# Scan input by two row halves of TensorE, with a mid-block state, and a two-level accumulating DMA

## The diff under test

The 64 steps of a block are put on the rows as two halves of 32 steps, each with its own starting state: rows 0 to 15 the state at the block's start, rows 32 to 63 the first 32 steps, rows 64 to 95 the last 32, rows 96 to 111 the state in the middle of the block. A unit's `v` becomes four matmuls of 64 rows and 256 columns, two (one of each row half, to different PSUM banks) before a semaphore and two behind it. The state in the middle of a block comes from one more matmul a block and one more copy on ScalarE. `mv` shrinks from 16 x 64 to 16 x 33 columns on 128 rows. The accumulating DMAs stop at 4 states and the identity matmuls add 4 instead of 2. The product for delta uses 32 rows at two places. In the experts, the lists of tokens are made one expert ahead instead of three, the first expert's transposes wait for its gathers pair by pair, and the last norm's statistics run one group ahead.

```diff
-LEFT = 2
+LEFT = 4
 def ut_copy(b): ...
-                    rows = BT if b == 0 and starts_layer(c) else BT + N
-                    act.activation(ut[q][b][0:rows, :], flat[j % 2][0:rows, :], ACT.Copy
-                                   ).then_inc(s["proj_read"], 1)
+                        i = act.activation(ut[q][b][0:KU, :], flat[j % 2][0:KU, :], ACT.Copy)
+                    if b:
+                        i = act.activation(ut[q][b - 1][MID_ROW:MID_ROW + N, :], flat[j % 2][MID_ROW:MID_ROW + N, :],
+                                           ACT.Copy)
+                    i.then_inc(s["proj_read"], 1)
 def dt_proj(g, c):
-                    for e in range(2):
-                        m = (2 * i + e) * P
-                        mm = pe.matmul(pp[slot][:, e, :], w_dt[:, m:m + P], dbc[:],
+                for e in range(2):
+                    for i in range(2):
+                        m, r = (2 * i + e) * P, i * DT_ROW
+                        mm = pe.matmul(pp[slots_[i]][:, e, :].rearrange("p (b t) -> p b t", b=NB), w_dt[r:r + ROWS, m:m + P], dbc[r:r + ROWS, :, TIME_ROW:KU],
                                        start=True, stop=True)
 def u_block(b): ...
-                        mm = pe.matmul(flat[slot][BT:BT + N, :], mv[from_q][from_b][:, :, BT - 1],
+                        mm = pe.matmul(flat[slot][0:N, :], mv[from_q][from_b][:, :, HT],
                                        ut[from_q][from_b][:], start=True, stop=True)
+                        if b:
+                            mm = pe.matmul(flat[slot][MID_ROW:MID_ROW + N, :], mv[q][b - 1][0:SPAN, :, HT - 1],
+                                           ut[q][b - 1][0:SPAN, :], start=True, stop=True)
+            def mid_state(g, c):
+                q, slot = c % 2, job_u(0, c, NB - 1) % 2
+                pe.wait_ge(s["moving_done"], NB * (g + 1))
+                pe.wait_ge(s["proj_read"], job_u(g, c, NB - 1) + 1)
+                take_waits(pe, s["waited_pe"])
+                pe.matmul(flat[slot][MID_ROW:MID_ROW + N, :], mv[q][NB - 1][0:SPAN, :, HT - 1],
+                          ut[q][NB - 1][0:SPAN, :], start=True, stop=True).then_inc(s["mid_done"], 1)
 def v_unit(g, c, u): ...
-                for h in range(N // HN):
-                    if c or u >= 2:
-                        pe.wait_ge(s["scan_done"], 2 * NU * g + 2 * u - 3 + h)
-                    mm = pe.matmul(pv[u % 2][:, h * HN:(h + 1) * HN, :], ut[q][b][:, et * P:(et + 1) * P],
-                                   mv[q][b][:, h * HN:(h + 1) * HN, :], start=True, stop=True)
-                mm.then_inc(s["v_done"], 1)
+                if c or u >= 2:
+                    pe.wait_ge(s["scan_done"], 2 * NU * g + 2 * u - 2)
+                def part(k, h):
+                    rows, to = slice(k * SPAN, (k + 1) * SPAN), slice(h * HN, (h + 1) * HN)
+                    return pe.matmul(pv[u % 2][:, to, k * HT:(k + 1) * HT], ut[q][b][rows, et * P:(et + 1) * P],
+                                     mv[q][b][rows, to, 0:HT], start=True, stop=True)
+                part(0, 0)
+                part(1, 1).then_inc(s["v_half_done"], 1)
+                pe.wait_ge(s["v_half_done"], NU * g + u + 1)
+                part(0, 1)
+                part(1, 0).then_inc(s["v_done"], 1)
 def n_sum(et): ...
-                    pe.wait_ge(s["eighths_added"], 16 * (ET * g + et + 1))
+                    pe.wait_ge(s["quarters_added"], 16 * (ET * g + et + 1))
                     for n in range(LEFT):
                         mm = pe.matmul(pY[:, 0:TC], ident[:], da[et][:, :, n, :], start=False,
                                        stop=(n == LEFT - 1), skip_group_check=True)
@@ GpSimd: three levels of accumulating DMA become two
-            items = [(1, "back", add_eighths(2)),
-                     (3, "back", add_quarters(3)),
-                     (5, "back", add_eighths(3)),
+            items = [(3, "back", add_quarters(3)),
                      (7, "own", add_quarters(0)),
-                     (9, "own", add_eighths(0)),
                      (11, "own", add_quarters(1)),
-                     (13, "own", add_eighths(1)),
                      (15, "own", add_quarters(2))]
@@ experts, TensorE
             make_list(0)
-            make_list(1)
             for e in range(NX):
                 hidden(e)
-                if e == 0:
-                    make_list(2)
-                    make_list(3)
-                elif e + 3 < NX:
-                    make_list(e + 3)
+                if e + 1 < NX:
+                    make_list(e + 1)
                 result(e)
```

More of the change, by code:

```diff
@@ L45 @@
 TJ = TC // P
-KV = BT + 64
+HT = BT // 2
+SPAN = P // 2
+TIME_ROW, MID_ROW = 32, 96
+KU = TIME_ROW + BT
+EDGE = HT + 1
 HN = 8
@@ L49 @@
 DBC = 96
-B_ROW, C_ROW = 32, 64
+B_ROW, DT_ROW, C_ROW = 32, 64, 80
+PAD = 32
+ROWS = 32
 U_FLOOR = 2.0 ** -80
 JOBS = 14
-LEFT = 2
+LEFT = 4
 P_NORM = 0
@@ L152, in build_mamba @@
         ident = sb("ident", [P, P])
-        tri = sb("tri", [BT, BT])
+        tri = sb("tri", [P, EDGE])
         zcol = sb("zcol", [P, 1])
@@ L161, in build_mamba @@
         xnT = [sb(f"xnT{q}", [P, DK, TC]) for q in range(2)]
-        tmp1 = sb("tmp1", [P, ET * TC])
-        t1 = tmp1[:, :].rearrange("p (e t) -> p e t", e=ET)
+        tmp1 = sb("tmp1", [P, PAD + ET * TC])
+        t1 = tmp1[:, PAD:PAD + ET * TC].rearrange("p (e t) -> p e t", e=ET)
         tmp3 = sb("tmp3", [P, ET * (TC + TAPS - 1)])
@@ L172, in build_mamba @@
         dl = [sb(f"dl{q}", [P, ET, TC]) for q in range(2)]
-        dbc = sb("dbc", [DBC, TC])
-        mv = [[sb(f"mv{q}{b}", [KV, N, BT]) for b in range(NB)] for q in range(2)]
-        ut = [[sb(f"ut{q}{b}", [KV, E]) for b in range(NB)] for q in range(2)]
+        dbc = sb("dbc", [DBC, NB, P])
+        mv = [[sb(f"mv{q}{b}", [P, N, EDGE]) for b in range(NB)] for q in range(2)]
+        ut = [[sb(f"ut{q}{b}", [P, E]) for b in range(NB)] for q in range(2)]
         da = [sb(f"da{e}", [P, NB, N, BT]) for e in range(ET)]
@@ L380, in prologue @@
                 act.wait_ge(s["zeroed"], 1)
+                act.wait_ge(s["ident_loaded"], 16 * (1 + NL))
+                act.wait_ge(s["padded"], 2 * NB + 2)
+                for to in (0, MID_ROW):
+                    act.activation(dbc[B_ROW:B_ROW + N, :, to:to + N],
+                                   ident[B_ROW:B_ROW + N, B_ROW:B_ROW + N].rearrange("p (o n) -> p o n", o=1
+                                                                               ).broadcast_to([N, NB, N]),
+                                   ACT.Copy).then_inc(s["one_set"], 1)
             def set_diag(l):
@@ L505, in dbc_copy @@
                     act.wait_ge(s["c_stored"], 16 * g)
[L506 removed]
+                act.activation(dbc[:, :, TIME_ROW:KU], flat[job_xp(0) % 2][0:DBC, 0:TC].rearrange(
+                    "p (b t) -> p b t", b=NB), ACT.Copy).then_inc(s["proj_read"], 1)
             def softplus_in(g, c):
@@ L538, in f, with mid_copy @@
                     act.wait_ge(s["proj_done"], job_u(g, c, b) + 1)
-                    rows = BT if b == 0 and starts_layer(c) else BT + N
-                    act.activation(ut[q][b][0:rows, :], flat[j % 2][0:rows, :], ACT.Copy
-                                   ).then_inc(s["proj_read"], 1)
-                return f
+                    if b == 0 and starts_layer(c):
+                        act.activation(ut[q][b][TIME_ROW:SPAN, :], flat[j % 2][TIME_ROW:SPAN, :], ACT.Copy)
+                        i = act.activation(ut[q][b][SPAN:KU, :], flat[j % 2][SPAN:KU, :], ACT.Copy)
+                    else:
+                        i = act.activation(ut[q][b][0:KU, :], flat[j % 2][0:KU, :], ACT.Copy)
[3 more added lines that the diff above has]
+                    i.then_inc(s["proj_read"], 1)
+                return f
+            def mid_copy(g, c):
+                q, j = c % 2, job_u(0, c, NB - 1)
+                act.wait_ge(s["mid_done"], g + 1)
+                act.activation(ut[q][NB - 1][MID_ROW:MID_ROW + N, :], flat[j % 2][MID_ROW:MID_ROW + N, :], ACT.Copy
+                               ).then_inc(s["mid_read"], 1)
             def exps(et, n0, n1):
@@ L582, in front @@
                     ut_copy(b)(0, 0)
+                mid_copy(0, 0)
                 for f in (xnT_scale, halo_front, xb_copy(0), xb_copy(1), halo_keep, conv_out(0)):
@@ L618, in _ @@
                      ("own", seed(1)),
-                     ("front", exps(0, 10, N)),
+                     ("front", exps(0, 10, 13)),
+                     ("front", mid_copy),
+                     ("front", exps(0, 13, N)),
                      ("pre", conv_out(0))]
@@ L670, in f @@
                     if i == 0:
+                        if c == 1:
+                            pe.wait_ge(s["mid_read"], 1)
                         pe.wait_ge(s["proj_read"], job_xt(g, c) + 1)
@@ L684, in f @@
                         ring(job_conv(g, c, i), 2 + slot)
+                        if i == 1 and c >= 2:
+                            pe.wait_ge(s["mid_read"], g)
```

(112 more changed lines are left out.)

30 lines of the change are left out of this document (9 added, 21 removed).

## What the kernel has to compute

```python
dA = jnp.exp(delta[..., None] * -jnp.exp(a_log))
mi = ALPHA * delta[..., None] * Bm[:, :, None, :] * xb[..., None]
def scan_fn(carry, inp):
    h, v = carry
    dA_t, mi_t, C_t = inp
    v = BETA * v + mi_t          # BETA = 0.6
    h = dA_t * h + v
    y_t = jnp.einsum('ben,bn->be', h, C_t)
    return ((h, v), y_t)
```

## Where the time went without the edit

| what | before |
|---|---|
| time, median of 3 | 2654.08 us (2652.47 to 2656.54) |
| profiled execution | 2656.64 us, span 2654.8 us |
| TensorE busy (matmul) | 2302.3 us, 87% |
| VectorE busy | 1989.9 us, 75% |
| GpSimd busy | 1921.3 us, 72% |
| ScalarE busy | 1710.9 us, 64% |
| mean DMA share, span 500 to 1000 us | 0.88 |

### Profiler output for the unedited kernel

How to read it: one execution, slowest core, us unless ns; L and a number is a source line. 1 busy time by engine, 2 the same in 40 slices (tenths; PEclk the granted TensorE clock), 3 DMA queues, 4 the chain that set the end, 5 groups by cost and what they waited for, 6 DMA issues and landing times. The chain is left out here.

```text
span 2654.8 us, 30769 instructions
## 1 busy us (share of the span) xinstructions
PE 2302.3 (87%) x8040; PEld 1378.0 (52%) x8040; DVE 1989.9 (75%) x3026; ACT 1710.9 (64%) x3950; POOL 1921.3 (72%) x1045
## 2 busy tenths in 40 slices
PE   6999999999999998999999999999999856239994
PEld 4455555555555555555555555555555436126662
DVE  1888888888888887888888888888888863762212
ACT  5777777777777777777777777777777624012223
POOL 1788888888888887888888888888888870036772
PEclk8999999999999999999999999999999875569997
DMA  5688888888888888889888888888888886214555
GB/s 171 113 158 157 154 157 156 156 155 156 157 154 157 154 159 153 159 157 165 156 157 157 155 157 155 156 156 155 156 155 155 151 135 210 90 32 95 98 103 149
DMA packets 294721, 390.23 MB, mean 147 GB/s; under 512 B 16864, under 2 KB 206560, under 8 KB 294560
## 3 DMA queue, kind: packets, MB, share of 16 engines
q0 software_dynamic: 215760, 257.98, 63.1%
q1 hardware_dynamic: 77280, 130.65, 15.2%
q10 hardware_dynamic: 1584, 0.54, 0.1%
HBM read 124.36 MB, written 34.08 MB: 60 GB/s over the span
## 5 line engine op out<-in xcount | busy, mean ns | idle before, releaser
L1039 POOL TENSOR_TENSOR da<-da,cb 128x1024 f32<-128x1024 f32 x512 | 1385.9, 2707 | 310.5 <-DVE first L942 183.1
L937 DVE TENSOR_TENSOR_SCAN da<-da,pv 128x512 f32<-128x512 f32 x1024 | 1193.9, 1207 | 17.7
L767 PE MATMUL pv<-mv,ut 128*128 128x512 f32 x2048 | 1020.1, 621 | 115.9 <-DVE da L937 115.9
L555 ACT ACTIVATE da<-dl,rate 128x256 f32<-128x256 f32 x2048 | 845.8, 495 | 34.9 <-PE pY L778 30.4
L767 PEld LDWEIGHTS pv<-mv,ut 128*128 128x128 f32 x2048 | 377.0, 194 | 510.2 <-DVE da L937 264.8
L931 DVE TENSOR_TENSOR pv<-pv,first 128x16 f32<-128x16 f32 x512 | 90.2, 176 | 246.0 <-PE pv L767 238.0
L662 PE MATMUL pp<-xnT,w_in 128*128 128x256 f32 x1024 | 253.5, 393 | 2.8 <-ACT xnT L448 2.8
L662 PEld LDWEIGHTS pp<-xnT,w_in 128*128 128x128 f32 x1024 | 205.9, 201 | 94.4 <-issue 68.0
L688 PE MATMUL pp<-tmp,wdiag 128*128 128x256 f32 x1024 | 239.6, 382 | 0.0
L1070 POOL DMA_DIRECT2D da<-da x128 | 214.6, 1677 | 30.3 <-DMA da<-da 29.3
L688 PEld LDWEIGHTS pp<-tmp,wdiag 128*128 128x128 f32 x1024 | 191.7, 190 | 76.9 <-issue 54.7
(11 more groups left out here) (153 smaller groups left out, 2625.6 us busy)
## 6 DMA issues: line engine op xcount, KB each, us to landing
da<-da POOLq DMA_DIRECT2D x128, 1024.0 KB, 8.5
cb<-c_rows SPq DMA_DIRECT2D x128, 512.0 KB, 5.9
da<-da POOLq DMA_DIRECT2D x128, 512.0 KB, 6.0
da<-da POOLq DMA_DIRECT2D x128, 256.0 KB, 6.9
xo<-seq SPq DMA_DIRECT2D x32, 256.0 KB, 4.4
seq<-xo SPq DMA_DIRECT2D x32, 256.0 KB, 2.2
w<-in_w SPq DMA_DIRECT2D x16, 512.0 KB, 5.5
x_in<-seq SPq DMA_DIRECT2D x31, 256.0 KB, 2.8
```

The lines of the kernel that those rows point to most:

```text
L555: ins_ = act.activation(da[et][:, :, n, :], dl[q][:, et, :].rearrange("p (b t) -> p b t", b=NB), ACT.Exp, scale=rate[c // NC][:, et, n:n + 1])
L767: mm = pe.matmul(pv[u % 2][:, h * HN:(h + 1) * HN, :], ut[q][b][:, et * P:(et + 1) * P], mv[q][b][:, h * HN:(h + 1) * HN, :], start=True, ...
L937: dve.tensor_tensor_scan(a[:, to], a[:, to], v[:, to], 0.0, ALU.mult, ALU.add).then_inc(s["scan_done"], 1)
L1039: pool.tensor_tensor(h, h, cb[:, b, :], ALU.mult).then_inc(s["p_done"], 1)
```

## Measured

Slower: a run takes 5.1% more time than it did.

The change made the kernel slower: 2791.7 us (median of 4 runs, 2786.01 to 2792.21) against 2655.31 us on the same chip, a ratio of 1.0507 with a 95% interval of 1.0485 to 1.0528. Faster had been forecast, 2578 us.

A forecast was written before the change was run, and what follows sets the result against it. TensorE was taken to bound the Mamba loop; 10.8 us saved less 4.4 and 4.2 us added nets about 2.2 us a chunk, 70 us in 32 chunks. With 6 us from the experts, 2654 - 70 - 6 = about 2578 us, range 2480 to 2760 us.

The forecast's parts named there:

- TensorE bounds the loop: Mamba loop: TensorE busy 61.0 of 65.0 us a chunk, with VectorE's scans waiting for its v product.
- the saving on the v product: Mamba loop, TensorE: v product from 31.6 to 20.8 us a chunk, 10.8 us off.
- The old v product: Mamba loop, TensorE: 64 records of 0.494 us, 31.6 us a chunk.
- The new v product: Mamba loop, TensorE: eight 256-column records a unit, 1.1 us side by side plus 0.2 us emptying, 1.3 us.
- the mid-block states: Mamba loop, TensorE: four added a chunk, eight records of 0.52 us, 4.2 us more.
- The sums: Mamba loop, TensorE: eight more sum matmuls, 16 records, 4.4 us more a chunk.
- The strongest way to the other side: v product: strictly ordered fp32 records save 2 us against 8.6 us added, ending near 2860 us; slower overall had chance 0.34.
- The semaphore between the two pairs: Inside each unit's v product: empties TensorE's pipeline once, put at 0.2 us.
- GpSimd's relief: Mamba loop: GpSimd loses its third DMA start, 6.5 us a chunk, off the path.
- The experts: Expert part: lists 2 and 3 leave the place between expert 0's two products, about 6 us off.

## Looking back

### Why the prediction was wrong

The main cause of the loss is added TensorE work. Time in the loop is counted in chunks of 256 steps, a chunk in 16 units; a unit's input for VectorE's scan is the v product. The change adds 7.9 us of matmuls a chunk to TensorE: four products for the state in the middle of a block, 3.9 us, and eight more matmuls in the sums over states, which held 5.2 us and now hold 9.2 us. They stand largely in the units in which VectorE waits for TensorE, and they lengthen the chunk by 6.0 us (64.8 us with both undone, 70.9 us with them). The rest of the change in the loop gives back only 1.1 us (65.9 us before, 64.8 us). With the mid-block states taken out the kernel took 2660 us instead of 2792 us; with the sums undone 2720 us; with both 2610 us, less than the 2655 us of before. The kernels without mid-block states leave out what the second half of each block starts from, so they show what the states cost and cannot replace the change.

- That TensorE bounds the loop was right in units 0 to 5 and 12 to 15 of a chunk, and wrong in units 6 to 11. There VectorE works nearly without a gap, as it also makes the next chunk's step sizes, and these units took 26.7 to 26.9 us in every kernel. The prediction took one bound for the whole chunk from shares of busy time (61 of 65 us), and so counted a saving for all 16 units.
- The step that failed is the saving on the v product, put at 10.8 us a chunk. With the added work taken out, the rest of the change saved 1.1 us a chunk, and 0.67 us of that is the product for delta, which the prediction did not count: it fell from 1.73 to 1.06 us in unit 5, and unit 5 from 5.17 to 4.39 us. By difference, about 0.4 us is left for the split v product.
- The old v product was mis-sized. It was put at 31.6 us a chunk from busy time per record (0.494 us). A record is shown as lasting into the next one, so a product is busy for 1.88 us where the next group starts after 1.72 us, and busy time holds half-clock stretches besides. From start to start at full clock the 16 products take 27.5 us.
- The new v product was put at 1.3 us and takes 1.40 us, close by luck: its columns were put at 1.1 us, where four pairs at 0.216 us are 0.86 us; the emptying at the semaphore was put at 0.2 us and costs 0.34 us; the change of rows, left out, adds 0.2 us. So a unit saves 0.32 us, 5.1 us a chunk, half of what was forecast, before the next point and the units in which nothing waits for it.
- What was left out: going between 64 and 128 rows. At each change the last pass before it and the first pass behind it take 0.31 to 0.32 us where 0.216 us is usual, about 0.1 us more each. Half of this falls on the neighbours: a group of full-row matmuls between two split products takes 0.2 us longer than before, 3.66 us for 3.46 us of convolution at full clock, which leaves 0.12 us of the 0.32 us. The Trainium skill, TensorEngine Tiling (Array Packing), section Tiling Modes, says that changing the tiling mode drains the engine; the trace agrees, with those 0.1 us on either side of each change.
- Of the added work the mid-block states were forecast rightly: 4.2 us, against 3.9 us from start to start, and with them taken out the chunk fell by 3.9 us. The sums were put at 4.4 us. Their slots grew by 4.0 us, waits included, but the chunk by only 2.1 us with the two-level sums in the kernel before, and 2.6 us in the kernel after: one sum stands where VectorE is the bound, and a part fills waits. So the sign hung on the saving: 10.8 - 8.6 us a chunk was forecast, 1.1 - 6.0 us was measured.
- The strongest way to the other side that was named, the two passes of an fp32 matmul in strict order so that only one of them overlaps, did not happen. The two row halves start together: in the trace their first passes begin 6 ns apart, and so do their second ones. The time, 2792 us, was on the other side for another reason.
- The semaphore between the two pairs was forecast to empty the pipeline for 0.2 us. From pair to pair it is 0.77 us, where two passes of 256 columns on full rows take 0.43 us: 0.34 us. About 0.1 us of it is the first pass after a stop: the second pass starts 0.31 us after it. The product for delta has that too, but its later passes follow after 0.21 us, so it is not a price of row halves.
- That GpSimd's relief lies off the path fits: two levels of accumulating DMA alone, in the kernel before, made it 50 us slower, and a third level put back in the kernel after made it 72 us faster. Both runs changed the sums as well, so GpSimd's part was not measured by itself.
- The experts gained 16.2 us, where 6 us were forecast. The wait between expert 0's two products gave about 6 us, as forecast. Expert 0's first product starts 155.5 us after the experts' first load, instead of 167.6 us, another 12 us; about 2 us were lost again later.

The lower granted clock is not the main cause. It falls to half where TensorE waits 1.6 and soon after 2.5 us for scans. From the fifth chunk to the 29th all of the half clock of the kernel after lies in units 6 to 11, where VectorE sets the pace and which are only 0.2 us longer than before. A small share of it is not ruled out: in the chunks with 10.2 us of half clock, units 12 to 15 took 21.0 us, in those with 6.8 us 20.3 us, a difference of 0.7 us beside a loss of 5.0 us a chunk. The kernel with neither mid-block states nor extra sums had the lowest clock in the loop, 0.92, and was the fastest.

What stays open is how much of the v product's saving would come back without the wait in it. The nearest row is the product for delta, the same eight records of 256 columns in pairs on two row groups, with no wait: 1.06 us against 1.40 us. By that the wait is worth about 0.34 us a unit, an estimate, as the row groups there have 32 rows. One wait more behind the v product cost 70 us.

### What to carry to other kernels

Read the bound by stretches of the period, unit by unit, and count a saving only in the units where the shortened engine is waited for, and an addition in full where it is put. A product that is split to run side by side on two row halves pays for what the split itself needs (extra states, a wait where both halves write one bank, and changes between row modes), and all of that is to be summed before the columns saved. The product for delta shows the good case: its parts write different buffers and need no state and no wait, and it went from 1.73 to 1.06 us. Take an instruction's price from start to start in a full stretch, not from its busy time per record.

### What the runs showed of the hardware

Two fp32 matmuls of 64 rows and 256 columns, one on each row half, with 128 columns of weights each, run side by side: their passes start 6 ns apart and four weight loads take 0.30 us together. After a wait or a change of row mode the second pass starts 0.31 to 0.32 us after the first, on row halves and on full rows alike; later passes follow after 0.21 to 0.216 us. So a pair alone, with the emptying behind it, takes 0.63 to 0.77 us. One behind the other, without emptying, its four passes would need 0.86 us at the full-row price (4 x 0.216), an estimate.

Four such halves with a wait in the middle took 1.40 us, and another 0.2 us from the full-row matmuls around them, against 1.72 us for two full-row matmuls of 512 columns: nearly nothing is left of the halved columns. Without a wait inside more is left: four matmuls of 32 rows and 256 columns, in pairs on two row groups, took 1.06 us with the changes of row mode at their ends, where four matmuls of 96 rows took 1.73 us one behind the other, 1.6 times the speed. The Trainium skill, TensorE: Matmul & The Clock Gate, Part 3 (Packing small matmuls), gives 3.07 times the speed for four row tiles of 32 rows; no run here shows that, as none runs more than two row tiles side by side.
